# Gap-bank users moved half a slot forward, the odd value tile's last tap and transposes one slot on, first inverse product ahead of the gram

### Which function is being tuned?

```python
q = silu(causal_conv4(x @ Wq.T)); k = ...; v = ...      # x already layer-normed
q, k = l2_norm(q), l2_norm(k)
alpha = exp(-exp(A_log) * softplus(x @ Wa.T + dt_bias))
beta = 2.0 * sigmoid(x @ Wb.T)
def step(S, inp):                                       # per batch and head
    q_t, k_t, v_t, a_t, b_t = inp
    kS = einsum('bhd,bhdv->bhv', k_t, S)
    S = a_t * (S - b_t * k_t (x) kS) + k_t (x) v_t
    return S, einsum('bhdv,bhd->bhv', S, q_t)
x = x + rms_norm(o) @ Wo.T
x = x + layernorm(x) @ sign(weight).T
x = x + attention(layernorm(x)); x = x + experts(layernorm(x))
```

### What does the change do?

In the order of TensorE the first inverse product `inv_a(j, 1)` now stands ahead of `gram(g, 0)`. The transposes `vtr` of tile `2g-1` leave the slot's start and go behind `gram(g, 2)`; VectorE's `vfin` of that tile leaves the end of the slot before and goes behind `inv_p(j, 1)` of this one; ScalarE's copy `vV` follows. The second decay of the first pair stands ahead of `squares`, and `decay(g, 1, 0)` behind it. The gap users of bank 0 go from behind `decay(g, 2, 1)` to behind `decay(g, 1, 1)`, their VectorE, ScalarE and GpSimd parts move with them, and the norm of GpSimd goes ahead of its substitution. In the decay of the third part the two 256-column mask matmuls become one of 512 columns. The SyncE row loads of item 1 are issued ahead of the loop.

```diff
--- before.py
+++ after.py
@@ -367,9 +367,10 @@
                                     spl[32 * k:32 * k + GH, r, :].rearrange("h (b t) -> h b t", b=2)).then_inc(s_rows[0], 16)
 
             rows_first()
+            rows(1)
             for n in range(NN):
                 blocks(n)
-                if n + 1 < NN: rows(n + 1)
+                if 0 < n < NN - 1: rows(n + 1)
                 if n == NN - 3: weights()
             e.wait_ge(s_gk, 3 * NN)
             for i in range(4):
@@ -437,7 +438,7 @@
 
             def gates(p):
                 if p:
-                    e.wait_ge(s_vV, 2 * (NG * p + 2 - LAG))
+                    e.wait_ge(s_vV, 2 * (NG * p + 2 - LAG) - 1)
                 b = bank[0 if p else 2]
                 e.matmul(b[0:80, :], wab[:, 0:80], xT[:, p % 3, :], start=True, stop=True).then_inc(s_gab, 1)
                 e.matmul(b[96:112, :], wab[:, 80:96], xT[:, p % 3, :], start=True, stop=True).then_inc(s_gab, 1)
@@ -452,7 +453,7 @@
                         e.wait_ge(s_vV, v)
                     else:
                         e.wait_ge(s_ktap, NK0)
-                    gap_wait(n + LAG)
+                        gap_wait(LAG)
                 e.matmul(vbank(v)[:, :], wqkv[:, ct * 128:(ct + 1) * 128], xT[:, (n // NG) % 3, :],
                          start=True, stop=True).then_inc(s_vproj, 1)
 
@@ -460,6 +461,8 @@
                 n, hh = v // 2, v % 2
                 if hh:
                     e.wait_ge(s_vV, v)
+                    if n + 1 < NN:
+                        gap_wait(n + 1 + LAG)
                 else:
                     e.wait_ge(s_vtap, v + 1)
                 e.wait_ge(s_vfin, v + 1)
@@ -485,7 +488,12 @@
                     e3 = bank[2][:, o:o + w].rearrange("p (k t) -> p k t", k=2)
                     e.matmul(e3, CR[0:6, hh, b * 256 + s0:b * 256 + s0 + 128], DR[0:6, hh, b, :, s0:256],
                              start=k == 0, stop=False, skip_group_check=True)
+                if i < 2:
                     ins = e.matmul(e3[:, :, 0:128], identb[:, :], emaskb[:, :, :], start=False, stop=True,
+                                   skip_group_check=True)
+                else:
+                    ins = e.matmul(bank[2][:, :].rearrange("p (b k t) -> p b k t", b=2, k=2), identb[:, :],
+                                   emaskb[:, :, :].unsqueeze(1).to_broadcast([128, 2, 2, 128]), start=False, stop=True,
                                    skip_group_check=True)
                 ins.then_inc(s_ge, 1)
 
@@ -848,30 +856,31 @@
                 has_k, has_g, has_i, has_j, has_w = LAG < s < NN, 0 <= g < NN, 0 <= i < NN, 0 <= j < NN, w >= 0
                 has_p = LAG <= s < NN - 1
                 if has_g: decay(g, 0, 0)
-                if 0 < g <= NN: vtr(2 * g - 1)
-                if has_g: gram(g, 0)
-                if has_g: decay(g, 0, 1)
+                if g == NN: vtr(2 * g - 1)
                 more(s, 0)
                 if has_j: inv_a(j, 1)
                 elif j < 0: fill(2)
                 more(s, 1)
-                if has_g: decay(g, 1, 0)
+                if has_g: gram(g, 0)
+                if has_g: decay(g, 0, 1)
                 if has_w: squares(w)
                 more(s, 2)
+                if has_g: decay(g, 1, 0)
                 if has_g: gram(g, 1)
                 if has_g: decay(g, 1, 1)
+                if gap(s, "gates") is not None: gates(s // NG)
+                if gap(s, "norm") is not None: norm(gap(s, "norm"), bank[0], s_vV, 2 * g - 1)
+                if gap(s, "signed") is not None: signed_mm(gap(s, "signed"), bank[0], s_vV, 2 * g - 1)
                 if has_j: inv_b(j, 1)
                 elif j < 0: fill(4)
                 more(s, 3)
                 if has_g: decay(g, 2, 0)
                 if has_g: gram(g, 2)
+                if 0 < g < NN: vtr(2 * g - 1)
                 if has_j: inv_c(j)
                 elif j < 0: fill(2)
                 more(s, 4)
                 if has_g: decay(g, 2, 1)
-                if gap(s, "gates") is not None: gates(s // NG)
-                if gap(s, "norm") is not None: norm(gap(s, "norm"), bank[0], s_vV, 2 * g)
-                if gap(s, "signed") is not None: signed_mm(gap(s, "signed"), bank[0], s_vV, 2 * g)
                 if has_g: vproj(2 * g)
                 if has_j: inv_d(j)
                 elif j < 0: fill(2)
@@ -1137,7 +1146,7 @@
                 has_l, p = s % NG == 0 and LAG < s <= NN, s // NG - 1
                 has_e = s % NG == NG - 1 and LAG < s < NN
                 if has_g: exp(g, 0)
-                if 0 < g <= NN: vV(2 * g - 1)
+                if g == NN: vV(2 * g - 1)
                 if has_g: exp(g, 1)
                 if has_l: lengths2(p)
                 if has_k: ktanh(2 * s)
@@ -1145,16 +1154,17 @@
                 more(s, 0)
                 more(s, 1)
                 if has_g: exp(g, 3)
+                if gap(s, "norm") is not None: norm(gap(s, "norm"))
                 if has_l: lengths3(p)
                 more(s, 2)
                 if has_g: exp(g, 4)
                 more(s, 3)
                 if has_k: ktanh(2 * s + 1)
+                if 0 < g < NN: vV(2 * g - 1)
                 if has_j: inv_n(j)
                 if has_g: exp(g, 5)
                 if has_j: inv_yf(j)
                 more(s, 4)
-                if gap(s, "norm") is not None: norm(gap(s, "norm"))
                 if gap(s, "gates") is not None: gates1(s // NG)
                 if has_k: ksq(2 * s)
                 if has_j: inv_o(j)
@@ -1611,6 +1621,7 @@
                 more(s, 0)
                 if has_j: inv_p(j, 1)
                 more(s, 1)
+                if 0 < g < NN: vfin(2 * g - 1)
                 if has_l: lengths3(p)
                 if has_k: kconv(2 * s + 1, [0])
                 if has_w: rms(w)
@@ -1618,15 +1629,14 @@
                 if has_g: am(g, 2)
                 if has_g: am(g, 3)
                 if has_l: lengths4(p)
+                if gap(s, "gates") is not None: gates1(s // NG)
+                if gap(s, "signed") is not None: signed(gap(s, "signed"), bank[0])
                 if has_k: kconv(2 * s + 1, [1])
                 if has_j: inv_y(j, 1)
                 more(s, 3)
                 if has_k: kconv(2 * s + 1, [2])
                 if has_g: am(g, 4)
                 if has_k: kfin(2 * s)
-                if gap(s, "norm") is not None: norm2(gap(s, "norm"))
-                if gap(s, "gates") is not None: gates1(s // NG)
-                if gap(s, "signed") is not None: signed(gap(s, "signed"), bank[0])
                 if has_g: am(g, 5)
                 if has_k: kfin(2 * s + 1)
                 more(s, 4)
@@ -1635,19 +1645,20 @@
                 if has_e: lengths1(s // NG)
                 more(s, 5)
                 if has_g: vconv(2 * g)
+                if has_j and has_g and not has_p: solve2(j)
                 if has_w: wout(w, 1)
-                if has_j: solve2(j)
+                if has_j and not (has_g and not has_p): solve2(j)
                 more(s, 6)
                 if has_i: inv_p(i, 0)
                 more(s, 7)
-                if gap(s + 1, "norm") is not None: norm(gap(s + 1, "norm"), 1)
                 if LAG < s < NN and s % NG > 2: gates2(s // NG, s % NG - 3)
+                if gap(s + 1, "norm") is not None: norm(gap(s + 1, "norm"))
                 if has_g: vfin(2 * g)
                 if has_g: vconv(2 * g + 1)
                 if has_i: inv_y(i, 0)
                 more(s, 8)
-                if gap(s + 1, "norm") is not None: norm(gap(s + 1, "norm"), 2)
-                if has_g: vfin(2 * g + 1)
+                if gap(s + 1, "norm") is not None: norm2(gap(s + 1, "norm"))
+                if g == NN - 1: vfin(2 * g + 1)
                 more(s, 9)
 
             norm(("sg", NP - 1))
@@ -1707,9 +1718,9 @@
                     e.wait_ge(s_ge, 6 * NN)
                     e.memset(SM[:, 0:2048], 0.0).then_inc(s_one, 1)
                     e.memset(SM[:, 4608:5120], 0.0).then_inc(s_one, 1)
-                if g < NN: substitute(g)
                 if gap(s + 1, "norm") is not None:
                     norm(gap(s + 1, "norm"))
+                if g < NN: substitute(g)
             e.wait_ge(s_r2, NN)
             for key in [k[:2] for k in NORMS[NI["sg", NP - 1]:]]:
                 norm(key)
```

### What does the profiler show before the change?

How to read it: one execution, slowest core, us unless ns; L and a number is a source line. 1 busy time by engine, 2 the same in 40 slices (tenths; PEclk the granted TensorE clock), 3 DMA queues, 4 the chain that set the end, 5 groups by cost and what they waited for, 6 DMA issues and landing times.

```text
span 1800.4 us, 32693 instructions
## 1 busy us (share of the span) xinstructions
PE 1643.3 (91%) x12639; PEld 997.0 (55%) x12639; DVE 1218.0 (68%) x2261; ACT 802.1 (45%) x1403; POOL 496.9 (28%) x986
## 2 busy tenths in 40 slices
PE   5788999999999999999999998888899899989998
PEld 1124666666665656666666766634445555544555
DVE  5946788888788878787576766656655764755443
ACT  5735456666555665555444443322233223323221
POOL 1022454635455453545454453000000000000000
PEclk9876899999899999899998998989999999999999
DMA  3000000000000000000000013000000000000000
GB/s 108 1 8 13 12 9 16 10 17 9 15 11 9 17 9 17 9 10 16 13 13 14 20 26 148 1 0 1 1 1 1 7 1 1 7 1 1 1 6 6
DMA packets 61338, 26.39 MB, mean 15 GB/s; under 512 B 54001, under 2 KB 57905, under 8 KB 60801
## 3 DMA queue, kind: packets, MB, share of 16 engines
q1 hardware_dynamic: 61184, 24.32, 5.1%
HBM read 16.37 MB, written 7.34 MB: 13 GB/s over the span
## 4 chain that ended last, share of the span: by engine, by line
PE 72%; DVE 15%; ACT 7%; issue 4%; SPq 1%; DMA 1%; POOL 0%; DVEq 0%; ACTq 0%
PE bank L817 6%; PE bank L801 6%; PE bank L508 6%; PE bank L804 6%; PE bank L456 4%; PE bank L486 3%; PE bank L547 3%; PE bank L536 3%; PE bank L488 3%; PE bank L764 2%; PE bank L636 2%; PE bank L558 2%; PE bank L565 2%; PE bank L425 2%; PE bank L609 2%
## 5 line engine op out<-in xcount | busy, mean ns | idle before, releaser
L1691 POOL TENSOR_TENSOR SU<-SU 128x28 f32<-128x28 f32 (+6 forms) x448 | 210.8, 470 | 35.2
L1313 DVE TENSOR_TENSOR AM<-bank,et 128x512 f32<-128x512 f32 x192 | 132.0, 690 | 121.8 <-PE bank L508 68.2
L1695 POOL TENSOR_TENSOR SU<-SU 128x28 f32<-128x28 f32 (+6 forms) x448 | 204.3, 456 | 35.1
L1009 ACT ACTIVATE et<-bank 128x512 f32<-128x512 f32 x192 | 115.7, 602 | 198.7 <-PE bank L488 198.4
L1670 POOL TENSOR_TENSOR st<-st,nh 128x4 f32<-128x4 f32 x16 | 16.6, 1036 | 555.4 <-DVE st L1211 534.5
L1234 DVE SCALAR_TENSOR_TENSOR vc<-vy,conv,vc 128x512 f32<-128x512 f32 x192 | 147.4, 768 | 5.6 <-ACT vc L957 1.0
L817 PEld LDWEIGHTS bank<-WQ,AM 128*128 128x128 f32 x1024 | 129.1, 192 | 32.4 <-issue 25.0
L1687 POOL MEMSET SU<- 128x32 f32 x32 | 5.0, 157 | 501.1 <-DMA SU<-scratch 501.1
L817 PE MATMUL bank<-WQ,AM 128*128 128x128 f32 x1024 | 138.0, 278 | 3.6 <-DVE X L1567 3.6
L801 PE MATMUL bank<-xnT,KQ 128*128 128x512 f32 x256 | 136.7, 616 | 0.0
L804 PE MATMUL bank<-xnT,KQ 128*128 128x512 f32 x256 | 132.4, 599 | 2.1 <-DVE AM L1557 2.1
(11 more groups left out here) (221 smaller groups left out, 3407.4 us busy)
## 6 DMA issues: line engine op xcount, KB each, us to landing
scratch<-AM SPq DMA_DIRECT2D x128, 48.0 KB, 1.8
SM<-SM SPq DMA_DIRECT2D x288, 2.0 KB
SU<-scratch SPq DMA_DIRECT2D x128, 32.0 KB
WQ<-in_wqkv_dram SPq DMA_DIRECT2D x1, 2048.0 KB, 8.5
KQ<-in_wg_dram SPq DMA_DIRECT2D x4, 512.0 KB, 7.8
KQ<-in_wu_dram SPq DMA_DIRECT2D x4, 512.0 KB, 8.4
WQ<-in_wd_dram SPq DMA_DIRECT2D x1, 2048.0 KB, 14.9
WQ<-in_wo_dram SPq DMA_DIRECT2D x1, 1024.0 KB, 8.8
```

What stands on the lines that cost most here:

```text
L1009: e.activation(et[:, q % 2, :], bank[2][:, :], ACT.Exp).then_inc(s_exp, 1)
L1313: e.tensor_tensor(dst, bank[(3, 1)[hh]][:, :].rearrange("p (k t) -> p k t", k=2), et[:, q % 2, :].rearrange("p (k t) -> p k t", k=2), ALU. ...
L1691: e.tensor_tensor(tmp[:, :, 0:k, 0:15 - k], sub[:, :, 0:k, k:k + 1].to_broadcast([128, 2, k, 15 - k]), sub[:, :, k:k + 1, k + 1:16].to_bro ...
L1695: e.tensor_tensor(sub[:, :, 0:k, k + 1:16], sub[:, :, 0:k, k + 1:16], tmp[:, :, 0:k, 0:15 - k], ALU.subtract).then_inc(s_su, 1)
```

### What were the times without the change?

| what | value |
|---|---|
| median of 3 executions | 1821.72 us (1817.61 to 1844.46) |
| profiled execution, its own time | 1802.19 us |
| span in the profile | 1800.4 us |
| granted TensorE clock, mean | 0.945 |
| TensorE matmul busy | 1643.3 us (91%) |
| VectorE busy | 1218.0 us (68%) |
| ScalarE busy | 802.1 us (45%) |
| GpSimd busy | 496.9 us (28%) |
| 500 to 1000 us: TensorE, VectorE, ScalarE busy | 470.14, 381.31, 274.30 us |

### What did the forecast say?

TensorE was taken to bound the loop. Gains of 25, 6 and 8 us make 39 us, less 19 us of new waits, so 20 to 24 us gained: 1798 us, range 1776 to 1820 us.

### Did it help?

The kernel now needs 3.1% less time.

| | before | after |
|---|---|---|
| median of 4 executions | 1819.66 us (1814.19 to 1844.46) | 1761.88 us (1757.09 to 1763.20) |
| profiled execution, own time | 1802.19 us | 1763.20 us |
| its span and granted clock | 1800.4 us, 0.945 | 1761.4 us, 0.943 |
| TensorE matmul busy | 1643.3 us | 1635.7 us |

The ratio is 0.9687, with a 95% interval of 0.9654 to 0.9721. A second comparison gave 0.9609 (0.9513 to 0.9706), with 1757.46 us for the kernel after. The predicted range began at 1776 us.

The account below looks back on a forecast made before the run.

Parts of the forecast that it names:

- the limiting engine: In the loop: TensorE is the bound, 94% busy from 500 to 1000 us.
- the merge saves one weight load of 0.10 us a tile, 6 us in all: Mask matmuls on TensorE: merging saves a weight load of 0.10 us twice a slot, some 6 us.
- gap users give 8 us back: Bank 0 before the value projection: earlier gap users recover 8 us of waits for the norm's copy, gates and signs.
- moving the odd tile takes away TensorE's wait for VectorE's last tap, 25 us: Slot start, odd value tile's transposes: their wait goes, about 0.8 us in each of some 31 slots, 25 us.
- new waits of 0.4 us between the first two grams and 0.2 us behind them, 19 us: Slot's first half: second gram waits 0.4 us; added VectorE and ScalarE work costs 0.2 us; 31 slots lose 19 us.
- the slower rival: Slot's middle: added VectorE and ScalarE work delays third gram pair and inverse over 1.3 us a slot; 1830 us, chance 0.05.

### Why was the prediction wrong?

It forecast 1798 us, 20 to 24 us less than before, by this sum: 25 us for the wait of the odd tile's transposes, 6 us for the merged masks and 8 us for the gap users, less 19 us for new waits in the slot's first half. Measured were 1761.88 us against 1819.66 us, 58 us less. The direction and the limiting engine were right. Two terms of the sum came out at about half of what they measured, two parts of the change had no term, the granted clock was left out of the gain, and the largest term was put down to the wrong part of the change.

**The main cause.** No single part of the change carries the 58 us. It is a sum of small savings in TensorE's stream, about 40 us at an equal granted clock (1808.8 against 1768.3 us, with each execution's time taken to a clock of 0.94 at 16 us for each 0.01), and the median clock rose from 0.934 to 0.944, which by the same rate is about the other 16 us. The 40 us are made up of:

- 14 us from the merged mask matmul. Added alone to the kernel before it brought 14.0 us at an equal clock, and taken alone out of the kernel after it cost 14.2 us.
- 13 us from the earlier gap users. With them put back where they were, the kernel after took 13 us more, and waits of 11.5 us for the norm's copy, 3.3 us for the gates and 2.6 us for the sign product came back, which the changed kernel does not have.
- 8 us from the first inverse product ahead of the gram: 8 us with the odd tile's move, and 6 to 9 us without it.
- 5 us are what is left. It fits two parts that the prediction did not price: the row loads issued early, worth 1 us when tried alone, and the place of VectorE's subtraction in the second solve, now ahead of an output update in the ten slots without key projections. TensorE's wait for that subtraction fell from 8.1 to 0.6 us. This last part was not tried alone. But such a slot takes 28.01 us at the full clock in the kernel before with the odd tile and the order changed, and 27.65 us in the kernel after with the masks unmerged, and putting the gap users back changes it by nothing (27.22 us both ways). By these rows I estimate some 4 us for it.

The parts depend on each other. The new order of TensorE (the inverse product first, squares ahead of the third decay) was worth 6 to 9 us on the kernel before, 16 us on that kernel with the odd tile moved, and 17 us inside the kernel after, where the odd tile is moved too.

**Step: the merge saves one weight load of 0.10 us a tile, 6 us in all.** This is the term that was mis-sized most clearly. In the stream a tile took 0.85 us as four short matmuls of alternating kind, and 0.63 us as two of one kind and one long one. That is 0.22 us a tile, and over 64 tiles 14 us. One load of 0.10 us is indeed gone; the starts of the instructions on the timeline show the whole price, and the busy time of that load does not.

**Step: gap users give 8 us back.** They gave 13 us. The wait for the norm's copy had been read; those for the gates and the sign product were only "a few more".

**Step: moving the odd tile takes away TensorE's wait for VectorE's last tap, 25 us.** The wait went, from 22.7 to 0.2 us, but the tile's move is not what made it a gain. With only the odd tile moved, the kernel was 8 us slower at an equal clock: the first gram now waited 1.07 us in nearly every slot, 29.0 us in 27 slots, for ScalarE's copy of the previous slot's output. In a slot of the kernel before, the tap ended 0.85 us behind the start of the mask matmul and that copy 1.10 us behind it, and the list of waits named only the tap. With the tile left in place and only the inverse product put first, the wait for the tap fell to 0.4 us all the same. The inverse product, 1.05 us of work with its inputs ready, covers both waits. Put back behind the gram in the kernel after, it brought the second wait back (29.3 us) and cost 17 us at an equal clock.

**Step: new waits of 0.4 us between the first two grams and 0.2 us behind them, 19 us.** The first came as forecast: 0.2 us at the second gram and 0.19 us at the decay ahead of it, which waits for the exponential of the decay before. The 0.2 us behind were not found in a plain slot; 0.1 us stands at the first gram in their place. So the odd tile and the order together were forecast to bring 6 us, 25 less 19, and brought 8. That this net came near was partly luck: the wait for the output copy was not seen, and the inverse product happened to cover it.

**Step left out: the granted clock.** The time was taken from the median of before, at its clock. A lower clock was named only in the slower rival, and a higher one nowhere. Kernels with the waits of 1.07 us were granted 0.925 and 0.923, and the kernel after 0.944 and 0.946. In the profile of the kernel after with TensorE's old order there are 14 stretches at the lower of the two clock levels between 205 and 1000 us; ten begin 1.2 to 2.2 us behind the end of such a wait, the other four 7.7 to 8.0 us behind one. That looks like a cause and was not proved to be one. The kernel before with the new order alone has no such wait in its plain slots, and its clock was lowest of all, 0.920, with falls that no wait precedes: at 454.53 us a third gram took 2.08 us and not 1.13, and TensorE's last idle time of over 0.3 us had ended 57 us earlier. The kernel before with the merged masks alone has the tap's wait, 22.6 us in 28 slots as before, and none for the output copy, and it was granted 0.924 where before has 0.934. The Trainium skill, on the page "TensorE: Matmul & The Clock Gate", section "A second HAM failure mode: psum-queue depth-cycling", tells of a kernel whose short idles between groups of matmuls make the clock swing between its two levels. The trace of the old order agrees with this; the new order alone speaks against it as the whole story. What sets the clock here stays open.

That an instruction with nothing to wait for stands still behind one that waits is what makes order worth time. In the slot starts of the kernel before, the inverse product ran only after the gram. The Trainium skill states the rule behind it on the page "PSUM — Partial Sum Buffer", section "Engine vs sequencer instructions": matmuls start and complete in program order. The timelines here agree; the inverse product moved ahead of the gram started 0.21 us behind the decay's mask.

### What carries over to other kernels?

A row of waits names the last releaser of the first instruction that stood still. Before a removed wait is booked as a gain, list what the next instruction in the same engine's order waits for, and when that ended. If it ends at nearly the same time, only work that is ready, put ahead of both, will bring the gain. Price a merged or dropped instruction by the distance between starts on the timeline, its neighbours' included. Where one code's time moves by 40 us with the granted clock, compare variants at an equal clock first: three of the five variants of the kernel before were some 8 to 14 us better at an equal clock while their real times showed nothing or a loss. Such a gain is real time only where the clock holds: the merged masks brought nothing on the kernel before at its clock of 0.924, and in the kernel after, at 0.946, their absence cost 16 us in the medians.

### What was not expected of the hardware?

The granted clock goes with the order of work, and by more than the waits explain. Median clocks went from 0.920 (the new order alone) to 0.950 (the kernel after with its masks unmerged, three executions) between kernels that differ in a few instructions and their order, worth 48 us at 16 us for each 0.01. The spread goes with the kernel too: in the second comparison the kernel after repeated within 3.5 us (1755.06 to 1758.49 us, four executions), where before spread over 49 us beside it (13 executions).
